# Post-norm decoder layer on one core: stacks placed straight from SBUF, work moved off VectorE, score and turned pieces ordered apart

**Profile.** How to read it: one execution, slowest core, us unless ns; L and a number is a source line. 1 busy time by engine, 2 the same in 40 slices (tenths; PEclk the granted TensorE clock), 3 DMA queues, 4 the chain that set the end, 5 groups by cost and what they waited for, 6 DMA issues and landing times.

```text
span 264.0 us, 4013 instructions
## 1 busy us (share of the span) xinstructions
PE 202.1 (77%) x1508; PEld 163.5 (62%) x1508; DVE 163.5 (62%) x338; ACT 110.0 (42%) x165; POOL 98.9 (37%) x93
## 2 busy tenths in 40 slices
PE   0488917723776679889859998999898698778993
PEld 0488806412453357455548788868687687678993
DVE  1742696623537976677967679885487835473344
ACT  5154022402305519754423957548953053411320
POOL 4421000000397949042051337384054671653301
PEclk9999977555667555555977999999999999999998
DMA  6146995654996152041000001101000001000101
GB/s 219 69 139 161 276 282 157 196 152 135 328 206 226 47 152 59 28 127 60 5 2 0 4 0 25 43 5 42 0 2 1 1 2 40 0 2 0 40 2 40
DMA packets 17219, 21.63 MB, mean 82 GB/s; under 512 B 2096, under 2 KB 14896, under 8 KB 17200
## 3 DMA queue, kind: packets, MB, share of 16 engines
q1 hardware_dynamic: 16656, 20.85, 27.7%
q10 hardware_dynamic: 544, 0.52, 0.6%
HBM read 15.86 MB, written 5.24 MB: 80 GB/s over the span
## 4 chain that ended last, share of the span: by engine, by line
PE 52%; DVE 19%; issue 8%; POOL 7%; ACT 6%; SPq 4%; DMA 3%; POOLq 0%; DVEq 0%; ACTq 0%
PE ffn_ps L993 13%; PE pv_ps L1074 6%; PE mlp_ps L993 5%; PE score_ps L1031 5%; PE mlp_ps L1099 4%; POOL x L466 4%; DVE rowmax L822 4%; PE turned_ps L1031 3%; PE mlp_ps L1143 3%; ACT probs L607 2%; SPq L349 2%; PE mlp_ps L1094 2%; PE turned_ps L993 2%; DVE hidden L938 2%; PE score_ps L1115 2%
## 5 line engine op out<-in xcount | busy, mean ns | idle before, releaser
L822 DVE TENSOR_REDUCE rowmax<-score_ps 128x4 f32<-128x1024 f32 x32 | 39.0, 1218 | 22.0 <-PE score_ps L1031 21.8
L607 ACT ACTIVATE probs<-turned_ps 128x1024 f32<-128x1024 f32 x32 | 32.8, 1024 | 42.2 <-PE turned_ps L1031 38.3
L1031 PE MATMUL score_ps<-k_stack,q_stack 48*128 48x256 f32 x128 | 25.7, 416 | 20.2 <-issue 7.5
L1031 PEld LDWEIGHTS score_ps<-k_stack,q_stack 48*128 48x128 f32 x128 | 16.3, 250 | 30.1 <-issue 14.1
L993 PE MATMUL ffn_ps<-x2t_hi,w_hi 128*128 128x256 f32 x100 | 31.3, 313 | 4.1 <-DVE hidden L938 2.3
L993 PE MATMUL ffn_ps<-x2t_lo,w_hi 128*128 128x256 f32 x100 | 28.7, 287 | 0.0
L993 PE MATMUL ffn_ps<-x2t_hi,w_lo 128*128 128x256 f32 x100 | 28.6, 286 | 0.0
L485 POOL TENSOR_TENSOR w_sum<-w_raw 128x1024 f32<-128x1024 f32 x4 | 9.5, 2388 | 49.7 <-DMA had_sb<-in_hadamard 49.7
L1074 PE MATMUL pv_ps<-probs,v_ext 128*32 128x256 f32 x256 | 24.0, 509 | 3.6 <-ACT shift_rows L651 2.0
L993 PEld LDWEIGHTS ffn_ps<-x2t_hi,w_hi 128*128 128x128 f32 x100 | 19.4, 194 | 7.1 <-DVE hidden L938 3.7
L451 POOL TENSOR_TENSOR rstd<-vareps,minus_half 128x2 f32<-128x2 f32 (+1 forms) x13 | 9.0, 690 | 37.8 <-DVE vareps L766 24.3
(11 more groups left out here) (164 smaller groups left out, 544.1 us busy)
## 6 DMA issues: line engine op xcount, KB each, us to landing
qk_scratch<-terms SPq DMA_DIRECT2D x32, 128.0 KB, 2.2
q_stack<-qk_scratch SPq DMA_DIRECT2D x16, 128.0 KB, 3.3
k_stack<-qk_scratch SPq DMA_DIRECT2D x16, 128.0 KB, 3.0
w_raw<-in_w_gate_up SPq DMA_DIRECT2D x4, 512.0 KB, 4.4
q_stack<-qk_scratch SPq DMA_DIRECT2D x16, 64.0 KB, 3.2
k_stack<-qk_scratch SPq DMA_DIRECT2D x16, 64.0 KB, 3.1
side_t<-in_side_cols SPq DMA_DIRECT2D x1, 1024.0 KB, 6.1
w_raw<-in_w_down SPq DMA_DIRECT2D x1, 1024.0 KB, 5.3
```

The source lines that it names most:

```text
L607: nc.scalar.activation(probs[:, n % RING], turned_ps[:].rearrange("p (i n) -> p i n", i=2), ACT.Exp, scale=SCALE).then_inc(exp_done, 1)
L822: nc.vector.tensor_reduce(out=rowmax[:, b % 2, h:h + 2, :], in_=score_ps[:].rearrange("p (h t n) -> p h t n", h=2, t=TT), axis=AX.X, op=AL ...
L1031: return nc.tensor.matmul(dst[:, o:o + S], stationary[rows, b % 2, hf, h // 2, t * P:(t + 1) * P], moving[rows, b % 2, hf, h // 2, :], sta ...
```

**Timings so far.**

- time, median of 3 runs: 264.5 us (264.09 to 264.93)
- profiled execution: own time, span: 265.78 us, 264.0 us
- mean granted TensorE clock: 0.834
- busy PE, DVE, ACT, POOL: 202.1, 163.5, 110.0, 98.9 us
- mean DMA share, 20 to 45 us and 60 to 80 us: 0.80, 0.88

**Computes.**

```python
x = layernorm(x + attention(x, w_q, w_k, w_v, w_o))         # softmax(q k^T / 4) v, 16 heads
x = layernorm(x + xattn(x, fside, ctx))                     # per batch: smooth-quant int8 linear (256 -> 2*128),
                                                            # silu(gate) * up, smooth-quant int8 linear (128 -> 256)
x = layernorm(x + (fwht(silu(x @ W1.T) * (x @ W3.T))) @ W2.T)   # 256 -> 1024 -> 256, Walsh-Hadamard transform in between
# layernorm(x) = (x - mean) / sqrt(var + 1e-5)
# smooth-quant: s = sqrt(amax_x / amax_w) per feature; x/s and w*s rounded to 8 bits per row
```

**Patch.** The two stacks become one tile with both sides (`e` = 0 for queries, 1 for keys). Of the first four chunks the terms are copied by DMA straight from SBUF to the stack, the high ones as soon as they are made; the last four still go by DRAM, with one write for each chunk in place of four. The one-hot rows are filled by ACT in place of POOL. Row maxima are written straight into the tile that PE turns, and ACT applies the sign in the copy behind it. The product with the reciprocal in the merge of heads goes from DVE to POOL, with two buffers, and the second transpose has a place of its own in the order. The residual add before the second norm goes from DVE to POOL. All norms but the last batch's third are applied by ACT as `x * rstd + offset`, with a small product on POOL for the offset, in place of DVE (first norm) and POOL (second and third). The subtraction of the rounding constant is one ACT instruction for both operands in place of one on POOL and one on ACT. A burst is split into a score piece and a turned piece, each with a place of its own, and all order tables are new. In these tables the 32 score pieces lie at ticks 3 to 119 and the turned pieces at 26 to 146, and the FFN of the first batch begins at tick 126, behind the last score piece; before, it began at tick 73 of 161, among the bursts. The number and shape of the matmuls is the same.

```diff
-        q_stack = sb("q_stack", [P, 2, 2, HG, S], f32r)
-        k_stack = sb("k_stack", [P, 2, 2, HG, S], f32r)
+        stack = sb("stack", [P, 2, 2, HG, 2, S], f32r)
...
 CHAIN
-            "proj": (29, 68, 87, 127),
+            "proj": (51, 111, 127, 162),
 FFN
-            "gate": ((73, 76, 80, 83), (114, 116, 119, 123), (142, 144, 146, 148)),
+            "gate": ((126, 129, 133, 137), (161, 163, 165, 168), (188, 190, 192, 194)),
-            "down_lin": ((98, 102, 106, 107), (136, 137, 138, 140), (157, 158, 159, 161)),
+            "down_lin": ((152, 154, 155, 156), (181, 183, 184, 186), (205, 206, 207, 208)),
 STEPS
-            "burst": (5, 7, 9, 11, 13, 15, 16, 17, 19, 22, 23, 24, 26, 30, 31, 33, 35, 42, 45, 48, 53, 57, 59, 63, 67, 70, 74, 77, 81, 94, 97, 100, 103, 111, 113, 118, 120),
+            "score": (3, 6, 8, 10, 12, 15, 18, 21, 25, 29, 33, 35, 39, 43, 47, 50, 54, 57, 60, 64, 67, 70, 73, 78, 81, 83, 86, 89, 98, 103, 116, 119),
+            "turned": (26, 28, 30, 32, 36, 38, 41, 44, 49, 52, 55, 58, 61, 63, 65, 69, 74, 77, 79, 84, 90, 102, 107, 110, 115, 117, 120, 122, 131, 135, 143, 146),
...
-            def write_term(c, term, made):
-                sp.wait_ge(made, c + 1)
-                for e in range(2):
-                    sp.dma_start(scratch[c, e, :, term], terms[:, c % 3, term, e, :].bitcast(f32)).then_inc(chunk_written[c], 16)
-            def load_stacks(c):
-                sp.wait_ge(chunk_written[c], 64)
...
+            def put(c, i, block, e, slots):
+                b, hf = divmod(c, 2)
+                rows = slice(ROW * i + HD * block, ROW * i + HD * (block + 1))
+                if c < DIRECT:
+                    src = terms[HD * HG * i:HD * HG * (i + 1), c % 3, slots, :].bitcast(f32)
+                else:
+                    src = scratch[c - DIRECT, i, :, :, slots, :]
+                sp.dma_start(stack[rows, b % 2, hf, :, e, :].bitcast(f32), src).then_inc(stacks_loaded[b % 2][hf], 16)
+            def place_high(c):
+                if c < DIRECT:
+                    sp.wait_ge(term_hi, c + 1)
+                else:
+                    sp.wait_ge(chunk_written[c - DIRECT], 16)
+                free_stack(c)
+                for i in range(2):
+                    put(c, i, 0, 0, 0)
+                    put(c, i, 0, 1, 3)
+            def place_low(c):
+                if c < DIRECT:
+                    sp.wait_ge(term_lo, c + 1)
...
+                for i in range(2):
+                    put(c, i, 1, slice(0, 2), slice(0, 2))
+                    put(c, i, 2, slice(0, 2), slice(2, 4))
+            def write_chunk(c):
+                sp.wait_ge(term_lo, c + 1)
+                sp.dma_start(scratch[c - DIRECT].rearrange("i d g t s -> (i d g) (t s)"),
+                             terms[:, c % 3].rearrange("p t s -> p (t s)").bitcast(f32)) \
+                    .then_inc(chunk_written[c - DIRECT], 16)
...
 POOL
-            def apply_norm(src, mv, rs, dst, done):
-                for k in range(TT):
-                    last = nc.gpsimd.tensor_scalar(dst[:, k, :], src[:, k, :], mv[:, k, 0:1], rs[:, k:k + 1],
-                                                   ALU.subtract, ALU.mult)
+            def scale_mean(rsqrt_made, neg_made, value, negated, rs, dst, done):
+                pool.wait_ge(rsqrt_made, value)
+                pool.wait_ge(neg_made, value)
+                nc.gpsimd.tensor_tensor(dst, negated, rs, ALU.mult).then_inc(done, 1)
+                for g in turns("pair", t):
+                    pool.wait_ge(rec_made, g + 1)
+                    nc.gpsimd.tensor_tensor(o_pair[g // 2 % 2][:, :, g % 2, :], o_turn[g % 2][:, :, 0:HD],
+                                            o_rec[g % 2][:, :, None].broadcast_to([P, S // 32, HD]),
+                                            ALU.mult).then_inc(paired, 1)
+                for b in due("pre_add", t):
+                    nc.gpsimd.tensor_tensor(mid[e][:], mid[e][:], x1[e][:], ALU.add).then_inc(pre2, 1)
 ACT
+            def fill_onehot(i):
+                nc.scalar.activation(stack[:, i, :, :, 1, :], head_row[:, None, :, None].broadcast_to([P, 2, HG, S]),
+                                     ACT.Copy).then_inc(onehot_made, 1)
+            def apply_norm(src, rs, off, dst, done):
+                for k in range(TT):
+                    last = nc.scalar.activation(dst[:, k, :], src[:, k, :], ACT.Identity, bias=off[:, k:k + 1],
+                                                scale=rs[:, k:k + 1])
+            def drop_constant(b, wrounded, xrounded, width, made):
+                act.wait_ge(wrounded, b + 1)
+                act.wait_ge(xrounded, b + 1)
+                nc.scalar.activation(quant[e][:, :, 0:width], scaled[e][:, :, 0:width], ACT.Copy,
+                                     bias=-ROUND).then_inc(made, 1)
 DVE
-                nc.vector.tensor_reduce(out=rowmax[:, b % 2, h:h + 2, :],
+                nc.vector.tensor_reduce(out=shift[:, c % 2].rearrange("p t (i r) -> p i t r", r=ROW)[:, :, :, DATA + g],
                                         in_=score_ps[:].rearrange("p (h t n) -> p h t n", h=2, t=TT),
                                         axis=AX.X, op=ALU.max).then_inc(max_done, 1)
-                    for t in range(TT):
-                        last = nc.vector.tensor_scalar(
-                            shift[:, t, :].rearrange("p (i r) -> p i r", r=ROW)[:, :, DATA:DEEP], heads[:, t], -1.0,
-                            None, ALU.mult)
...
-                nc.vector.tensor_tensor(o_pair[:, :, hg % 2, :], o_turn[:, :, 0:HD],
-                                        o_rec[:, :, None].broadcast_to([P, S // 32, HD]), ALU.mult).then_inc(paired, 1)
...
-                    nc.vector.tensor_tensor(mid[e][:], mid[e][:], x1[e][:], ALU.add).then_inc(pre2, 1)
 PE
-            def burst(n):
-                m = n - LAG
...
+            def scores(n):
+                if n % 4 == 0:
+                    pe.wait_ge(stacks_loaded[b % 2][hf], 128 * (b // 2 + 1))
+                if n:
+                    pe.wait_ge(max_done, n)
+                for t in range(TT):
+                    for gh in range(2 * n, 2 * n + 2):
+                        last = score(score_ps, gh, 0, DATA, t)
+            def turned_scores(m):
+                if m % 4 == 0:
+                    pe.wait_ge(shift_placed[b % 2][hf], 32 * (b // 2 + 1))
+                if m:
+                    pe.wait_ge(exp_done, m)
+                for t in range(TT):
+                    for gh in range(2 * m, 2 * m + 2):
+                        last = score(turned_ps, gh, 1, DEEP, t)
```

More of the change, by code:

```diff
@@ L87, in postln_decoder_layer @@
         rstd = two("rstd", [P, TT], f32)
+        negmean = two("negmean", [P, TT], f32)
+        offset = two("offset", [P, TT], f32)
         x1 = two("x1", [P, TT, D], f32)
@@ L122, in postln_decoder_layer @@
             ctx_t = sb("ctx_t", [P, B, D], f32, early)
-            terms = sb("terms", [P, 3, 2, 2, S], f32r, early)
+            terms = sb("terms", [P, 3, 4, S], f32r, early)
         w1_hi = sb("w1_hi", [P, 2 * KT, F], f32r)
@@ L166, in postln_decoder_layer @@
         row_zeroed, row_loaded, onehot_made = sem("row_zeroed"), sem("row_loaded"), sem("onehot_made")
-        chunk_written = [sem(f"chunk_written{c}") for c in range(CHUNKS)]
+        chunk_written = [sem(f"chunk_written{c}") for c in range(DIRECT, CHUNKS)]
         stacks_loaded = [[sem(f"stacks_loaded{i}_{hf}") for hf in range(2)] for i in range(2)]
@@ new lines, in postln_decoder_layer @@
+            "proj": (51, 111, 127, 162),
+            "stat1": (30, 73, 87, 115),
+            "pow1": (4, 28, 35, 50),
+            "apply1": (27, 67, 81, 107),
+            "turn1": (59, 118, 136, 167),
+            "amax1": (34, 78, 92, 119),
+            "root1": (9, 32, 37, 52),
+            "fact1": (40, 80, 94, 121),
+            "spread1": (71, 124, 140, 172),
+            "scale1": (42, 85, 98, 123),
+            "qscale1": (44, 86, 104, 125),
+            "wrow1": (76, 128, 153, 177),
@@ new lines, in postln_decoder_layer @@
+            "round1": (37, 75, 97, 117),
+            "xround1": (15, 34, 43, 56),
+            "quant1": (40, 76, 98, 119),
+            "wcopy1": (42, 77, 99, 120),
+            "qturn1": (85, 130, 157, 180),
+            "qcopy1": (45, 79, 101, 122),
+            "up": (88, 134, 159, 182),
+            "hid": (54, 90, 112, 131),
+            "hid_up": (55, 91, 113, 130),
+            "silu": (49, 83, 104, 124),
+            "act": (59, 93, 114, 132),
+            "turn_act": (99, 138, 164, 187),
@@ new lines, in postln_decoder_layer @@
+            "amax2": (62, 95, 116, 135),
+            "root2": (24, 38, 51, 62),
+            "fact2": (64, 96, 117, 136),
+            "spread2": (104, 141, 166, 191),
+            "scale2": (67, 99, 118, 137),
+            "qscale2": (68, 101, 120, 138),
+            "wrow2": (109, 147, 171, 193),
+            "round2": (61, 90, 111, 130),
+            "xround2": (26, 41, 53, 63),
```

(96 more changed lines are left out.)

287 lines of the change are left out of this document (98 added, 189 removed), and 16 rows, old and new, of the table STEPS.

**Forecast.** Bounds: the terms' way to the stacks up to 40 us, half-clock PE and nearly full DVE from 45 to 120, PE and small steps after 145. Savings of 6, 5 and 2 us sum to 13, giving 251.5 us, range 240 to 263.

**After the run.** The kernel now needs 7.6% less time.

The changed kernel took 244.63 us (median of 4 runs, 242.88 to 245.58) beside 264.36 us of the kernel before on the same chip: a ratio of 0.924, 95% interval 0.919 to 0.930, or 19.7 us less. The profiled execution has a span of 243.8 us. In this document medians are over all executions of a kernel and ratios leave out the slow ones, since some executions of one and the same kernel take 1.5% or more longer than its fastest; this moves no median by more than 0.7 us.

What follows compares the result with a forecast made beforehand.

Steps and rivals of the forecast that it cites:

- sum of three separate terms: Whole kernel: 6 us for direct placing, about 5 us for DVE relief and split, about 2 us for norms; 13 us in all.
- Chunk 1 in place near 31 us rather than 39.6, and 6 of the 8.6 us counted: Start, up to 40 us: direct placing brings chunk 1 earlier; 6 us counted because later chunks still share full DMA engines.
- the eight writes up to 31.7 us: Start of the chain: SP was said to issue eight writes of chunks 0 and 1 up to 31.7 us, then seven loads.
- About 5 us for DVE's relief and the split, and 2 us for two norms: DVE nearly full, 80 to 100 us: relief and burst split save about 5 us; two late-chain norms about 2 us.
- The length of a norm: Late chain: 2.44 us on POOL becomes 1.5 us, from two ACT instructions at 0.42 us and a POOL product near 0.7 us.
- The sum itself: Whole kernel: the terms' savings added to 13 us, giving 251.5 us.
- Up to 10 us more if the clock recovers earlier: Rival gain: scores fill PE's early idle time; if the clock recovers earlier, up to 10 us more; no own chance given.
- More FFN work left behind the last attention piece, the way to 269 us: PE, 60 to 120 us: less to fill waits, clock longer at 0.5, FFN left over; about 269 us; slower had 0.10.

**Why the prediction was right, and which of its sizes were wrong.**

The forecast was 251.5 us, between 240 and 263, and faster with a chance of 0.86. Measured were 244.6 us beside 264.4. The direction and the place, the attention half, were right. The sum of three separate terms was not how the time came about, so that it came within 7 us is in part luck.

The main cause of the 19.7 us is that the moved work and the direct placing pay only in the new orders, and there they pay 14.5 us and, with the one-hot rows, 12.0 us; the new orders alone cost 8.0. With the new orders and the split of the bursts, but stacks, one-hot rows, merge product, add and norms as before, the kernel took 271.2 us, 8.0 us more than the kernel before (263.2 us beside it). With the relief added (merge product and residual add on POOL, norms on ACT) it took 256.7 us, and with the direct placing and the one-hot rows on ACT added too 244.6. In the old orders the relief alone took 265.3 us beside 263.4, the direct placing alone 270.3 beside 263.6 (the one-hot rows were not tried there), and the split alone 263.8 beside 263.6. That it is an interplay with the orders is shown by these times; how much of it is that the order tables suit just these parts, and that the parts put into the old orders got no orders made for them, stays open, since no other set of tables was tried.

The gain lies ahead of the point where the granted clock stays at 1.00. This stretch takes 113.1 us in place of 135.4 us, with nearly as many matmuls: 14.9 us less waiting and 7.4 us less busy time, where the busy time is in part another mix of matmuls. Over the whole span PE waits 15.8 us less and is busy 4.4 us less.

- **Chunk 1 in place near 31 us rather than 39.6, and 6 of the 8.6 us counted.** The price was right in the changed kernel, by another way: with all chunks by DRAM again it took 251.5 us, 6.9 us more. Chunk 1 was in place at 32.8 us and its first row maximum came 6.3 us earlier than before. But without the placing this maximum came only 2.7 us later (36.9 us in place of 34.2), and another 2.8 us later (39.7 us) with the one-hot rows on POOL as well, so about half of the head start was the earlier first matmul. Of the 7.9 us of PE idle time that came back without the placing, 6.3 us were waits for the shift rows, the negative row maxima on their way to the stack (9.3 us in place of 3.0), and the first maximum of chunk 2 came 5.4 us later. That the price met the 6 us is luck. The chain was also misread: the eight writes up to 31.7 us are those of chunks 2 and 3, put ahead of chunk 1's loads in SP's order, and the writes of chunks 0 and 1 were issued by 19.3 us. Whether another order of SP alone would have brought chunk 1 forward was not tried.
- **About 5 us for DVE's relief and the split, and 2 us for two norms.** This is the term that was mis-sized: with product, add and norms put back the changed kernel took 260.5 us, 15.9 us more, where the two terms make 7 and hold the sign and the split as well. The step that failed was to count DVE's time only where DVE was nearly full. DVE instructions stand ahead of row maxima that PE waits for (8.9 us of such waits in place of 6.0), and norms stand ahead of PE's transposes (5.8 us in place of 1.3). Of the 14.4 us of span that came back 7.1 were idle PE and 7.3 busy PE, at a mean clock of 0.839 in place of 0.873. With the merge product alone put back it took 5.4 us more. The length of a norm was forecast well, 1.5 us: two ACT instructions of 0.59 us and a POOL product of 0.20 us are 1.4 us, though each of the two lengths was off (0.42 and 0.7 us).
- **The sum itself.** Terms were added as if each would hold in any order. They don't: the relief was worth 14.5 us in the new orders without direct placing, and minus 1.9 us in the old ones, where the chain from 55 to 83 us ran over a wait of 5.7 us while the shift rows were on their way, and over POOL's sums of the down weights.
- **Up to 10 us more if the clock recovers earlier.** It did. The clock stays at 1.00 from 120 us on in place of 142 us, and the mean granted clock rose from 0.834 to 0.873. With a low level of 0.50 this makes, as an estimate, 62 us at the low level in place of 88 us ((1 - clock) x 2 x span). The matmuls took 4.4 us less in the whole span, so it is part of the result, not an addition of 10 us.
- **More FFN work left behind the last attention piece, the way to 269 us.** More was left, and it cost little: from the last batch's projection to the end it takes 72.9 us in place of 68.8 us, 4.1 us. It ran at full clock, not at the half clock of the forecast.
- **Not foreseen:** the one-hot copy on POOL held up the first weights' split on DVE (3.88 us in place of 1.10 us). Moving it to ACT let the first matmul start at 7.7 us in place of 10.5 us; with the copy put back on POOL the kernel took 246.2 us, 1.6 us more, which is barely clear of noise.

**What to carry to other kernels.**

Price a piece of work by what stands behind it in its engine's order, and who waits for that, not by its own length or its engine's share: 17 us of DVE work taken away were worth nothing in the old orders and 15 us in the new ones. When a change moves work and order together, put each part back into the new kernel and put it alone into the old one; if the two prices differ, the parts hang together and no sum of single terms will forecast the whole. Don't count on the clock to double the gain: with the moved work put back 7.1 us of idle time came with 7.3 us of busy time, but with the stacks by DRAM again 7.9 us of idle time came with 2.3 us less busy time. And look at SP's order before a new way for the data: what chunk 1 waited for were the writes of two other chunks ahead of its loads.

**What the runs showed of the hardware.**

A DVE instruction that reads SBUF can be held until the POOL instruction beside it ends. In the kernel before, the timeline shows the merge product, 0.29 us alone, at 1.73 us beside a POOL subtraction:

```profile
90.21 2.35 POOL L493 TENSOR_TENSOR w_sum_lo<-w_sum,w_sum_hi 128x1024 fp32r<-128x1024 f32 x1
...
90.98 1.73 DVE L851 TENSOR_TENSOR o_pair<-o_turn,o_rec 128x128 f32<-128x128 f32 x1
```

and the view of the tile `o_pair` of that kernel gives the spread (minimum, median, maximum ns; first and last start):

```profile
L851 DVE TENSOR_TENSOR o_pair<-o_turn,o_rec x16: 291/291/1727, 51.0 to 191.3; 128x128 f32<-128x128 f32 x16
```

The residual add had a mean of 1.22 us where its shortest was 0.69 us; on POOL it took 1.28 us. On POOL, in the changed kernel, the sixteen products took 0.39 to 0.41 us each:

```profile
L551 POOL TENSOR_TENSOR o_pair<-o_turn,o_rec x16: 392/402/410, 51.7 to 160.4; 128x128 f32<-128x128 f32 x16
```

The Trainium skill, page "SBUF — State Buffer", section "SBUF: two separate sides", says that DVE and GpSimd share a pair of ports, that the one that starts first holds it for its whole instruction, and that a DVE instruction with two SBUF inputs is among those that need it. The traces agree: the POOL subtraction starts first, at 90.21 us, and ends at 92.56; the product ends at 92.71 us, 0.15 us later. The row maxima, which read PSUM, stay at 1.18 to 1.23 us throughout.

Two SBUF operands are not needed for it. The sign of the row maxima, one operand and a constant, was held up in the same way in the kernel before, and it stands between the row maxima and PE's turning of them (its spread in ns, then two of them beside a POOL subtraction of 2.37 us that starts at 87.89 us):

```profile
L835 DVE TENSOR_SCALAR shift<-rowmax x16: 157/168/1982, 34.7 to 169.1; 128x8 f32<-128x8 f32 x16
```

```profile
88.30 2.06 DVE L835 TENSOR_SCALAR shift<-rowmax 128x8 f32<-128x8 f32 x2
```

The two end at 90.36 us, 0.1 us after the subtraction. The changed kernel has no such instruction. What this alone is worth no run shows.

Placing from SBUF to SBUF was not quicker per transfer: 128 KB took 6.0 us in the median from issue to landing, and 4.4 us from the DRAM scratch in the same kernel, though at other times and beside other traffic. What it spares is the write ahead of the load.
